# A graph block on one core: gathered rows kept in deeper rings, and the turned x moved to DRAM

## The edit

The first stage's ring of gathered rows gets 12 slots, staged 10 steps ahead. It lies in the room of the turned x, which `tables` now also stores to DRAM (`xturned`), and from which it is loaded by pairs of blocks into a ring of 3 for all three passes of the attention. One-hots have a ring of their own of 5 slots. The four gathers of a step count up two semaphores instead of four. ScalarE's and SyncE's programs of the first stage are unrolled. In the second stage indices, rows and logits get rings of 10, staged 8 steps ahead.

```diff
-SLOTS = 6
-AHEAD = 4
+SLOTS = 12
+AHEAD = 10
+HOTS = 5
+XSLOTS = 3
+TRIP = 6
-XAHEAD = 3
+XAHEAD = 8
+    xturned = nc.dram_tensor("xturned", [BLOCKS // 2, P, 2, KC * NB], F32).ap()
...
             for n in range(BLOCKS):
+                sp.wait_ge(turned_sb, n + 1)
+                sp.dma_start(xturned[n // 2, :, n % 2, :], x_room[:, n, 0:KC * NB]).then_inc(turned_stored, 16)
                 sp.wait_ge(h_kept, 2 * n + 2)
...
-        msg = sb("msg", [EP, SLOTS, ST, ROW])
-        hot = sb("hot", [EP, SLOTS, ST, NB])
+        msg = x_room[:].rearrange("p b d -> p (b d)")[:, 0:SLOTS * ST * ROW] \
+            .rearrange("p (u j r) -> p u j r", u=SLOTS, j=ST)
+        hot = sb("hot", [EP, HOTS, ST, NB])
...
-        xs = sb("xs", [P, 2, KC * NB])
+        xs = sb("xs", [P, XSLOTS, 2, KC * NB])
...
-        gathered = [[sem(f"gathered{u}_{j}") for j in range(ST)] for u in range(SLOTS)]
+        gathered = [[sem(f"gathered{u}_{h}") for h in range(2)] for u in range(SLOTS)]
...
-                stage(k + AHEAD, (u + AHEAD) % SLOTS, summed, s * (STEPS + 1) + k + (2 * AHEAD - SLOTS + 2))
+                stage(k + AHEAD, (k + AHEAD) % SLOTS, summed, s * (STEPS + 1) + k + (2 * AHEAD - SLOTS + 2))
...
                 for part, first, trips in PARTS:
-                    with act.Fori(0, trips) as t:
-                        for u in range(SLOTS):
+                    for t in range(trips):
+                        for u in range(TRIP):
                             step(s, part, first, t, u)
...
-                for j in range(ST):
-                    dve.wait_ge(gathered[u][j], s * (TRIPS * 16) + t * 16 + (first_trip + 1) * 16)
+                for h in range(2):
+                    dve.wait_ge(gathered[r][h], (s * (STEPS // SLOTS) + (k // SLOTS + 1)) * (16 * ST // 2))
...
-                                            x_room[:, bass.ds(pair * 2, 2), c * NB:(c + 1) * NB], start=c == 0,
+                                            xs[:, pair % XSLOTS, :, c * NB:(c + 1) * NB], start=c == 0,
...
-    idx = sb("xidx", [P, XRING, XT], I32)
-    msg = sb("xmsg", [P, XRING, XT, XROW])
+    idx = sb("xidx", [P, SPAN, XT], I32)
+    msg = sb("xmsg", [P, SPAN, XT, XROW])
...
-                dve.wait_ge(gathered[u], (visit * RING.count(u) + (w // XRING + 1)) * (16 * XT))
+                dve.wait_ge(gathered[u], (visit + w // SPAN + 1) * (16 * XT))
```

More of the change, by code:

```diff
@@ L263, in build, with tables @@
         combine(nc, scope, x_all, gate, y_dram, y_sb, y_loaded, out)
-def tables(nc, scope, x, src, dst, W, att_src, att_dst, xedges, table, x_room, ident, ones, zeros, node, agg, sd_all,
+def tables(nc, scope, x, src, dst, W, att_src, att_dst, xedges, table, xturned, x_room, ident, ones, zeros, node, agg, sd_all,
            topall, src_i, dst_f, neg_base, step_group, step_block, sweeps, keys, spare, xs_i, steps,
@@ L342, in tables @@
         h_kept = sem("h_kept")
+        turned_stored = sem("turned_stored")
         row_stored = [sem(f"row_stored{u}") for u in range(XU)]
@@ L368, in _ @@
                         .then_inc(row_stored[n % XU], 16)
+            sp.wait_ge(turned_stored, 16 * BLOCKS)
             for u in range(XU):
@@ L592, in tables, with edges @@
     nc.all_engine_barrier()
-def edges(nc, scope, x, W_qkv, W_out, b_out, gbias, table, xmix, x_room, ident, ones, zeros, node, sd_all, ad_b,
+def edges(nc, scope, x, W_qkv, W_out, b_out, gbias, table, xturned, xmix, x_room, ident, ones, zeros, node, sd_all, ad_b,
           ex_self, topall, agg, src_i, dst_f, neg_base, step_group, step_block, sweeps, keys, spare, late,
@@ L645, in edges @@
         opened = sem("opened")
-        gathered = [[sem(f"gathered{u}_{j}") for j in range(ST)] for u in range(SLOTS)]
-        assert BLOCKS * (STEPS // SLOTS) * 16 < 65536
+        gathered = [[sem(f"gathered{u}_{h}") for h in range(2)] for u in range(SLOTS)]
+        assert BLOCKS * (STEPS // SLOTS) * (16 * ST // 2) < 65536
         hot_ready = sem("hot_ready")
@@ L674, in edges @@
         kx_ready = sem("kx_ready")
-        xs_loaded = [sem(f"xs_loaded{h}") for h in range(2)]
+        xs_loaded = [sem(f"xs_loaded{n}") for n in range(XSLOTS)]
         xin_loaded = [sem(f"xin_loaded{h}") for h in range(2)]
@@ L679, in edges @@
         block = ctx.enter_context(nc.Block())
-        TRIPS = STEPS // SLOTS
+        TRIPS = STEPS // TRIP
         PICK = 3 * 2 * GH
+        HALF = BLOCKS // 2
         BESIDE = ST * PICK
-        assert TRIPS * SLOTS == STEPS
+        assert TRIPS * TRIP == STEPS and STEPS % SLOTS == 0 and STEPS % HOTS == 0
         PARTS = (("max", 0, 8), ("max_end", 8, 1), ("context", 9, 25), ("context_end", 34, 1), ("mix", 35, 25),
@@ L706, in edges @@
         for name, first_trip, trips in PARTS:
-            for k in range(first_trip * SLOTS, (first_trip + trips) * SLOTS):
-                if k >= SLOTS and k % SLOTS not in TAKES[name] and len(SORT_AT) < len(SORT):
+            for k in range(first_trip * TRIP, (first_trip + trips) * TRIP):
+                if k >= TRIP and k % TRIP not in TAKES[name] and len(SORT_AT) < len(SORT):
                     SORT_AT[k] = len(SORT_AT)
@@ L729, in rows_of, with load_turned @@
                 return bass.ds(b * NB + p.start, p.stop - p.start)
-            def load_turned(b, h):
-                sp.dma_start(xs[:, h, :], x_room[:, bass.ds(b, 1), 0:KC * NB].rearrange("p a n -> p (a n)")) \
-                    .then_inc(xs_loaded[h], 16)
+            def load_turned(i):
+                sp.dma_start(xs[:, i % XSLOTS], xturned[i % HALF]).then_inc(xs_loaded[i % XSLOTS], 16)
             def load_x(b, h):
@@ L747, in _ @@
             with sp.Fori(0, n_sweeps) as s:
-                for h in range(2):
[L749 to L756, removed]
+                for i in range(XSLOTS):
+                    load_turned(i)
+                for i in range(2 * HALF):
+                    part, t, u = ("max", i // 3, i % 3 * 2 + 1) if i < HALF - 1 else \
+                        ("max_end", 0, 1) if i == HALF - 1 else ("context", i - HALF, 4)
+                    sp.wait_ge(part_taken, takes_done(s, part, t, u))
+                    load_turned(i + XSLOTS)
+                for h in range(2):
                     load_x(h, h)
                     load_own(h, h)
-                with sp.Fori(0, BLOCKS // 2 - 1) as t:
+                for t in range(HALF):
                     for h in range(2):
@@ L762, in _ @@
                         store_mixed(t * 2 + h, h)
-                        load_turned(t * 2 + (2 + h), h)
-                        load_x(t * 2 + (2 + h), h)
-                        load_own(t * 2 + (2 + h), h)
+                        if t < HALF - 1:
+                            load_x(t * 2 + (2 + h), h)
+                            load_own(t * 2 + (2 + h), h)
+                    if t + XSLOTS < HALF:
+                        load_turned(2 * HALF + t + XSLOTS)
                     for h in range(2):
-                        sp.wait_ge(xo_stored[h], s * (32 * (BLOCKS // 2)) + t * 32 + 32)
+                        sp.wait_ge(xo_stored[h], s * (32 * HALF) + t * 32 + 32)
                     sp.sem_inc(xo_free, 1)
[L769 to L774, removed]
         @block.gpsimd
@@ L784, in _ @@
             with pool.Fori(0, n_sweeps) as s:
-                with pool.Fori(0, TRIPS) as i:
+                with pool.Fori(0, STEPS // SLOTS) as i:
                     for u in range(SLOTS):
@@ L792, in _ @@
                                 msg[:, u, j, :], None, table[:, :],
-                                bass.IndirectOffsetOnAxis(ap=idx[:, u, j:j + 1], axis=0)).then_inc(gathered[u][j], 16)
+                                bass.IndirectOffsetOnAxis(ap=idx[:, u, j:j + 1], axis=0)).then_inc(gathered[u][j // 2], 16)
         @block.scalar
@@ L811, in keep_turned @@
                 act.wait_ge(hot_turned, done)
-                nc.scalar.copy(hotT[:, u % 2, :, :], psT[:, 0:ST * EP].rearrange("p (j e) -> p j e", j=ST)) \
+                nc.scalar.copy(hotT[:, u, :, :], psT[:, 0:ST * EP].rearrange("p (j e) -> p j e", j=ST)) \
                     .then_inc(hotT_ready, 1)
             def step(s, part, first, t, u):
-                k = t * SLOTS + (first * SLOTS + u)
+                k = (first + t) * TRIP + u
                 act.wait_ge(logits, s * STEPS + k + 1)
-                nc.scalar.activation(w_p, lg[:, u, :, :], ACT.Exp).then_inc(weights, 1)
-                nc.scalar.activation(msg[:, u, :, D:ROW], lg[:, u, :, :], ACT.Exp).then_inc(weights_kept, 1)
-                keep_turned(u + 2, s * (STEPS + 3) + k + 3)
-                stage(k + AHEAD, (u + AHEAD) % SLOTS, summed, s * (STEPS + 1) + k + (2 * AHEAD - SLOTS + 2))
+                nc.scalar.activation(w_p, lg[:, k % SLOTS, :, :], ACT.Exp).then_inc(weights, 1)
+                nc.scalar.activation(msg[:, k % SLOTS, :, D:ROW], lg[:, k % SLOTS, :, :], ACT.Exp) \
+                    .then_inc(weights_kept, 1)
+                keep_turned(k % 2, s * (STEPS + 3) + k + 3)
```

(71 more changed lines are left out.)

4 lines of the change are left out of this document (2 added, 2 removed).

## The computation

```python
edge_index = jnp.stack([src, dst])                      # 200,000 edges, dst sorted
xn = _layernorm(x, axis=-1)                             # x: 6250 x 256
x = x + gat(xn, edge_index, ...) + linear_attention(xn) # 4 heads of 64; 4 heads of 32
x = x + gated_experts(_layernorm(x), xedges, ...)       # 131,072 edges, 4 heads of 4 scores
return x

# gat: per edge a softmax weight, then a weighted sum of source rows per destination
h = (x @ W).reshape(n, HEADS, OUT_C)
alpha = leaky_relu(a_src[src] + a_dst[dst])
ex = exp(alpha - segment_max(alpha, dst)[dst])
out = segment_sum(h[src] * (ex / segment_sum(ex, dst)[dst])[..., None], dst)
# gated_experts: a second gat over rows of 16 scores gives each row its 2 of 4 experts;
# out += gate[..., e] * (gelu(x @ W1[e] + b1[e]) @ W2[e] + b2[e])
```

## Where the time went without the edit

| | before |
|---|---|
| median of 3 runs | 5370.78 us |
| profiled execution, its own time | 5368.94 us |
| its span | 5367.2 us |
| PE / DVE / ACT / POOL busy | 66% / 56% / 29% / 49% |
| DMA, gathers' queue (q0) | 234.67 MB |
| code queues: q14 / q8 | 249 packets, 2.04 MB / 95 packets, 1.56 MB |

### Profiler output for the unedited kernel

How to read it: one execution, slowest core, us unless ns; L and a number is a source line. 1 busy time by engine, 2 the same in 40 slices (tenths; PEclk the granted TensorE clock), 3 DMA queues, 4 the chain that set the end, 5 groups by cost and what they waited for, 6 DMA issues and landing times. The chain is left out here.

```text
span 5367.2 us, 87661 instructions
## 1 busy us (share of the span) xinstructions
PE 3547.7 (66%) x16927; PEld 2874.9 (54%) x16928; DVE 2979.3 (56%) x8979; ACT 1535.0 (29%) x5066; POOL 2652.1 (49%) x2767
## 2 busy tenths in 40 slices
PE   5555566665556666666555547888888888888870
PEld 4444444444444444444444446676667676666760
DVE  5566555555556665666667564444444444444448
ACT  3222222222222222222222223333333333333310
POOL 1555555555555555555555505445445455444540
PEclk9777777777777777777777758888888888888865
DMA  5222333332333333333322331111111111110118
GB/s 120 79 78 78 82 84 81 82 86 78 84 88 94 102 100 101 104 101 102 94 78 75 76 71 30 19 19 19 19 19 19 21 19 18 21 19 19 20 13 238
DMA packets 224339, 355.95 MB, mean 66 GB/s; under 512 B 65811, under 2 KB 143829, under 8 KB 223995
## 3 DMA queue, kind: packets, MB, share of 16 engines
q0 software_dynamic: 114560, 234.67, 18.8%
q1 hardware_dynamic: 100568, 108.63, 7.4%
q10 hardware_dynamic: 8867, 9.05, 0.6%
HBM read 293.66 MB, written 45.66 MB: 63 GB/s over the span
## 5 line engine op out<-in xcount | busy, mean ns | idle before, releaser
L791 POOL DMA_INDIRECT msg<-table,idx x1680 | 1632.8, 972 | 1301.7 <-ACT rel L806 828.4
L1473 POOL DMA_INDIRECT xmsg<-xtable,xidx x1060 | 1003.7, 947 | 993.6 <-ACT xidx L1490 671.6
L1159 PE MATMUL psS_e<-msg,hot 128*125 128x260 f32 x3360 | 1175.4, 510 | 273.8 <-issue 162.1
L1159 PEld LDWEIGHTS psS_e<-msg,hot 128*125 128x125 f32 x3360 | 810.9, 253 | 506.3 <-issue 334.0
L888 DVE TENSOR_TENSOR room<-room,psS_e 125x260 f32 x842 | 356.5, 423 | 366.4 <-remote 163.0
L1024 DVE TENSOR_TENSOR msg<-msg,psW_e 128x1024 f32<-128x1024 f32 x420 | 509.6, 1213 | 7.7 <-issue 0.5
L1076 PE MATMUL psD_e<-ad_b,hotT 125*128 x1684 | 134.5, 182 | 572.5 <-issue 169.2
L812 ACT CAST hotT<-psT_e 125x512 bf16<-125x512 f32 x422 | 244.8, 580 | 921.3 <-remote 633.2
L1668 PE MATMUL psY<-w,hid 128*125 128x256 f32 x1600 | 466.2, 432 | 48.6 <-issue 48.0
L1012 DVE TENSOR_REDUCE look<-psD_e 128x32 f32<-128x96 f32 x420 | 106.6, 254 | 696.5 <-remote 550.6
L1065 PEld LDWEIGHTS psT_e<-ident,hot 128*125 128x125 f32 x1692 | 313.8, 235 | 255.3 <-ACT hotT L812 178.7
(11 more groups left out here) (314 smaller groups left out, 4770.3 us busy)
## 6 DMA issues: line engine op xcount, KB each, us to landing
msg<-table,idx POOLq DMA_INDIRECT x1680
experts_out<-y_room SPq DMA_DIRECT2D x101, 224.0 KB
y_back<-experts_out SPq DMA_DIRECT2D x25, 896.0 KB
xmsg<-xtable,xidx POOLq DMA_INDIRECT x1060
xs<-x_all SPq DMA_DIRECT2D x100, 125.0 KB
table<-hrow SPq DMA_DIRECT2D x50, 113.8 KB
x_all<-in_x SPq DMA_DIRECT2D x5, 1120.0 KB
xin<-in_x SPq DMA_DIRECT2D x50, 112.0 KB
```

Source lines behind the costliest of these rows:

```text
L791: nc.gpsimd.indirect_dma_start(msg[:, u, j, :], None, table[:, :], bass.IndirectOffsetOnAxis(ap=idx[:, u, j:j + 1], axis=0)).then_inc(gath ...
L1159: last = nc.tensor.matmul(psS[:, u % 2, j // GT, 0:ROW], hot[:, u, j, :], msg[:, u, j, :], start=j % GT == 0, stop=j % GT == GT - 1)
L1473: nc.gpsimd.indirect_dma_start(msg[:, u, j, :], None, xtable[:, :], bass.IndirectOffsetOnAxis(ap=idx[:, u, j:j + 1], axis=0)).then_inc(gat ...
```

## Forecast, written ahead of the run

It took the pauses in both stages to be instruction loads, not waits for rows. Saving 38 us, less perhaps 10 us for storing x and perhaps 10 us for ScalarE's code, netted about -20 us: 5350 us, range 5180 to 5460 us.

## Measured

The kernel now needs 0.63% more time.

The changed kernel takes 5408.46 us (median of 10 runs, 5396.06 to 5417.91), the kernel before 5372.29 us beside it (10 runs, 5362.22 to 5392.14). The ratio is 1.0063, interval [1.0048, 1.0079]: some 34 us slower by 0.0063 x 5372.

The account below looks back on a forecast made before the run.

Parts of the forecast that it names:

- The rings bring nothing by themselves: Both stages: deeper rings gain nothing alone, as GpSimd issues gathers when ScalarE stages them, at the same pace at any depth.
- VectorE does not wait for gathered rows in the pauses: Both stages: in pauses of 5 to 7 us VectorE is not waiting for gathered rows; one step's had landed 15 us before.
- the other reading: Pauses are after all waits for rows: the step falls to GpSimd's 5.0 us, time about 4530 us; chance one in seven.
- The pauses are code: Pauses are loads of instructions: 17 packets in 267 us near the first stage's end, about as many as the pauses.
- VectorE loses two of some thirty instructions a step: First stage: about a sixteenth less VectorE code, so 7 fewer pauses of 5.4 us, 38 us saved.
- Storing x costs 10 us: Preparation: storing the turned x adds perhaps 10 us.
- ScalarE's straight code costs 10 us: ScalarE's program, a loop until now, is unrolled; its code adds perhaps 10 us.
- the slow side: ScalarE's straight code brings half of VectorE's packets, pausing 55 times for 2 us on the path: about 5480 us.

## Looking back

### Why the prediction was right and wrong

The main cause of the 0.63%: VectorE's loop of the second stage, 355 instructions a trip, came to lie at a worse place in its code, because the unrolled program ahead of it has 449 executed instructions fewer (23,081 instead of 23,530 in all). With the kernel before moved to that place by 63 idle instructions far ahead of the loop, and nothing else changed, the time is 1.0097 [1.0066, 1.0128] of what it was. The changed kernel, moved by 112 such instructions to a place at which the loop loads next to no code, takes 0.9956 [0.9942, 0.997] instead of 1.0063.

In going from the kernel before to the changed one the sum is: the place +0.97%; the deep leads, that is staging 10 and 8 steps ahead instead of 4 and 3, +0.49% (the changed kernel 1.0063, with both leads put back and the loop held at that place 1.0014); the rest of the change -0.83% (1.0014 against 1.0097, leads and place the same). By construction these add up to +0.63%. They come from different occasions, each ratio with an interval of 0.15 to 0.3% either way, and the terms depend on each other: at places where the loop loads next to no code the deep leads cost 1.06% (0.985 with both put back, 0.9956 with both deep).

How the place costs its time is seen only in part. Six idle instructions, which bring 105 packets of code where there were none, add 57.6 us to VectorE's waits for nothing that the profile shows ahead of `xhi`, the first operation of a step, and 38.6 us to its waits for TensorE's picks (from 3300 to 4900 us: 147.9 to 205.5 and 358.3 to 396.9). Between the kernel before and the changed one, which both load code there (103 and 101 packets), it is the waits for the picks that grew, from 354.2 to 405.2 us. The unmoved kernel before has a profile only from an occasion on which it took 5372.29 us, where it took 5285.19 us (1.6% less) beside the moved one. From first to last reading of the picks its first stage takes 2932.6 us there and 2881.0 us moved, 1.8% less; its second takes 1990.1 and 1991.0 us. So the moved kernel loses in the second stage.

The forecast was some 20 us less, and 34 us more came. That 5408.46 us lies within the range of 5180 to 5460 us is luck: none of its terms is the one that decided. Point by point:

- *The rings bring nothing by themselves, since GpSimd gathers when ScalarE stages, and staging keeps its pace at any depth.* Right for the first stage: with its lead of 10 kept and the second's put back the ratio is 1.0022, with both put back and the loop at the same place 1.0014, and the intervals overlap. For the second stage it was too mild: the deeper lead costs about 0.4% (1.0063 to 1.0022 when it alone is put back). It is seen at the start: from the stage's first gather to its first expert output 54.9 us instead of 28.6. In the four other profiles with the lead of 3 and all gathers it is 28.4 us, in the other with the lead of 8 it is 54.8. The end gives back some 10 us (last output to VectorE's last `xprod`, its reading of the picks there, 72.3 us instead of 83.2).
- *VectorE does not wait for gathered rows in the pauses.* Right. In the first stage its program waits for a step's gathers just ahead of the operation that pauses, so the line alone does not tell; the semaphore events do: of 72 pauses of over 4 us ahead of `look`, its reading of TensorE's picks, 66 end within 0.13 us of TensorE's pick and one, the stage's first, with a gather. Deeper rings left 543.0 us of such waits in the first stage where 550.6 us were. So the time of 4530 us that the other reading would have given did not come.
- *The pauses are code.* Wrong; this step of the prediction failed first. With two of the four gathers of a step left out the pauses vanish (one wait of 3.2 us is left ahead of the first stage's readings of the picks), and the kernel takes 4080.77 us against 5279.47, while with one of four left in the code packets of the second stage still come five a trip. Where the second stage loads no code at all in 1600 us, with both leads put back, 77 waits remain there, 358.3 us in all. What brings them is gathers issued without a gap: four take 5.0 us, a step without pauses takes 4.8. TensorE's results reach the waiting engines late, behind such a run: in the second stage of the kernel before all 88 pauses of over 4 us end 0.8 to 2.6 us after a run's last gather. By what path is open; the 19 GB/s of the second stage speak against the rows' traffic alone. That near the end of the first stage the 17 packets of code were about as many as the pauses was a coincidence.
- *VectorE loses two of some thirty instructions a step, a sixteenth of its code, so 38 us fewer pauses in the first stage.* The size came near by luck, the reason fell. VectorE loses one instruction a step (449 in all over 420 steps). At one place and with the old leads the rest of the change is worth -0.83%, and the first stage goes from 2881.0 to 2838.7 us, -42 us. But code packets over the whole run rise from 249 to 312, and pauses are not code. The 42 us are one profile against one: the changed kernel's first stage with the deep lead, at the same occasion, is 2873.9 us. Which part gives the 0.83% (two semaphores a step instead of four, programs without loops on ScalarE and SyncE, the stored x, more slots) was not tried.
- *Storing x costs 10 us.* At most about 6: the first `look` starts at 158.2 instead of 152.2 us, with all that changed ahead of it.
- *ScalarE's straight code costs 10 us, or on the slow side 55 pauses and 5480 us.* Neither is to be seen: 63 more packets in the run, and the first stage 21 us shorter. The slow side that came has another cause.
- *The second stage.* The sum had no term for it, and this is the step that decided: from the first to the last `xprod` it grew by 65 us, three times what the first stage gained. The source of VectorE's loop there is all but unchanged, yet in this loop code does count. With both leads put back the stage takes 1808.5 us from the first to the last expert output where no code is loaded, and 1889.2 us with six idle instructions ahead of it; the kernel before, at the changed kernel's place, takes 1892.7 us. The forecast looked for code in the unrolled first stage, where the extra packets cost nothing that shows, and not in the loop.

On the last point the Trainium skill, page "Runtime: NRT & Kernel Launch", section "Instruction fetch mechanics", says that a "taken branch whose target isn't in the current 2-page window forces a DMA fetch of the target page before execution can continue", while the next page of straight code is fetched as the current one runs. The traces agree in kind: five packets each trip and waits of up to 4.5 us in the loop at one place, none and 1.1 us six instructions earlier. They differ in the size: the page has blocks of 16 KiB, the packets here are 8.2 KB (0.88 MB / 108).

### What to carry to other kernels

Before a change of under 2% is credited to what it does, look at the instruction queue inside each long loop, and move the loop by some idle instructions ahead of it: here that alone was worth 1.0 to 1.6%, more than the change itself. Deeper prefetch did not help here, where the pauses did not wait for rows, and a deep lead let the issuing engine issue in one go at the start of a stage, which went with results that came late for the others. A pause that a profile puts down to "remote" is best tested by taking out the suspect: halving the gathers showed in one run that the pauses hang on them, which the rows of the trace had left to argument.

### What the runs showed of the hardware that was not expected

- While GpSimd issued 46 us of gathers back to back at the second stage's start (0.95 us each, 0.30 us apart), single matmuls of 0.2 to 0.5 us stood 2 to 3 us apart, and a result that the profile has as ended at 3226.3 us released ScalarE at 3258.8 us. Later in that stage all 88 pauses of over 4 us in the kernel before end 0.8 to 2.6 us after the last gather of a run.
- The effect is not in proportion to the gathers: with two a step instead of four it is gone (4.82 us a step), and one instead of two adds almost nothing (4047.79 against 4080.77 us, one run each).
- Six idle instructions ahead of a loop of 355 brought 105 code packets in 1600 us where there had been none, and 1.6% of the kernel's time.
- With the pauses gone, at one and two gathers a step, TensorE's granted clock in the first stage was 0.93 and 0.91 instead of 0.75.
